# A two-layer attention and mixture-of-experts kernel: bf16 planning tables, maps partly loaded during the attention, keys first in its prologue

## What was changed

In `expert_ffn` the 16 map pieces get other steps: one instead of four falls before the routed experts, the rest are spread evenly. The waits for the last added rows leave the end of the stage and stand before the attention's first load of tokens. In `normed_attention` the prologue makes keys before queries, the scales of the first two batches in one go, the statistics of the other batches in later steps, and the spread of the first batch in two halves; three of the eight parts of the maps are loaded in the last batch's steps. In `routed_maps` the one-hot tables and the code of each pick are bf16, a pick's number is split into a group and a lane, its weight into three bf16 parts which are multiplied in a product of their own after the token numbers, and experts are picked in four pieces instead of two. The core of the diff:

```diff
-    MDENSE, DENSE_STEP, MSTEP = 4, 8, 6
-    MAP_AT = {2 + DENSE_STEP * i if i < MDENSE else DENSE + 2 + MSTEP * (i - MDENSE): i for i in range(MAPS)}
+    MDENSE, MSENT = 1, DENSE - 3
+    MAP_AT = {2 if i < MDENSE else MSENT + (NU - 6 - MSENT) * (i - 1) // (MAPS - 2): i for i in range(MAPS)}
...
+    def until_rows_sent(eng):
+        for q in range(2):
+            eng.wait_ge(core.rows_sent[q], 16 * ((NR + 1 - q) // 2))
+    core.until_rows_sent = until_rows_sent
...
@@ end of the expert step, on SyncE and again on GpSimd @@
-            for q in range(2):
-                eng.wait_ge(y_sent[q], 16 * ((NR + 1 - q) // 2))
...
@@ normed_attention @@
-    ITEMS_AT = {-17: ("X0", "X1"), -16: ("Q0",), -15: ("Q1",), -14: ("K1",), -13: ("K0",),
-                -6: ("q0a", "q1a"), -5: ("k1a",), -4: ("k0a", "V1"), -2: ("q0b", "q1b"),
-                -1: ("k1b", "V0"), 0: ("k0b",), 13: ("O0",), 14: ("O1",)}
+    ITEMS_AT = {-17: ("X0", "X1"), -16: ("K0",), -15: ("K1",), -14: ("Q0",), -13: ("Q1",),
+                -6: ("k0a", "k1a"), -5: ("q0a",), -4: ("q1a", "V1"), -2: ("k0b", "k1b"),
+                -1: ("q0b", "V0"), 0: ("q1b",), 13: ("O0",), 14: ("O1",)}
...
-    EARLIER = {(0, "k1a"): 1, (0, "k0a"): 1, (1, "X0"): 3, (1, "X1"): 3}
+    EARLIER = {(0, "K0"): 2, (0, "K1"): 3, (0, "Q0"): 2, (0, "Q1"): 2, (0, "k0a"): 4, (0, "k1a"): 4,
+               (0, "q0a"): 3, (0, "q1a"): 3, (1, "X0"): 3, (1, "X1"): 3}
+    LATER = {0: -2, 1: 2}
+    FIRST_LOW_AT = {-11: (0, 1), -9: (2,), -8: (3,)}
...
-    STATS_AT, SCALES = {-14: 4, -13: 8, -6: 12}, -6
-    NORMED = ("q0", "q1", "k1", "k0")
+    STATS_AT = {-5: range(4, 6), 0: range(6, 9), 1: range(9, 12), 2: range(12, 15), 3: range(15, 16)}
+    SCALES = {-5: slice(4, 6), 3: slice(6, 16)}
+    NORMED = ("k0", "k1", "q0", "q1")
+    HALF_SPREAD = {-13: slice(0, 2), -11: slice(2, 4)}
...
+            def other_tokens():
+                for b in range(2, B):
+                    eng.dma_start(X[:, BT * b:BT * (b + 1), :], kept(b)).then_inc(x_rest, 16)
+
+            def early_maps():
+
+                for n in ("V0", "V1", "k0b", "k1b", "q0b", "q1b"):
+                    is_freed(eng, (B - 1, n))
+                side_of = lambda part, k: core.maps[part, :, :, k, :].rearrange("e p n -> p e n")
+                eng.dma_start(r32(core.Ml03[:, 0, :, :]), side_of(1, 0)).then_inc(core.early_in, 16)
+                for k in EARLY:
+                    eng.dma_start(r32(core.Mh[:, k, :, :]), side_of(0, k)).then_inc(core.early_in, 16)
...
+            core.until_rows_sent(eng)
+            for b in range(2):
+                eng.dma_start(X[:, BT * b:BT * (b + 1), :], kept(b)).then_inc(x_first, 16)
+            for b in range(B):
+                eng.dma_start(dcT[:, :, DCA * b:DCA * (b + 1)],
+                              ctx_d[b, :, MAIN:S].rearrange("(k p) n -> p k n", p=P)).then_inc(dctx_in, 16)
+            norm_weights()
...
-            eng.wait_ge(x_first, 16)
-            scales(0, BT)
-            eng.sem_inc(first_scales, 1)
...
-            eng.wait_ge(x_second, 16)
-            scales(BT, 2 * BT)
+            eng.wait_ge(x_first, 2 * 16)
+            scales(0, 2 * BT)
             eng.sem_inc(all_scales, 1)
...
+            def spread_of(part_):
+                v = ss[:, H * part_.start:H * part_.stop]
+                w = [lw[:, i, H * part_.start:H * part_.stop] for i in range(3)]
+                eng.tensor_scalar(v, v, 1.0 / HD, 1e-6, ALU.mult, ALU.add).then_inc(vseq, c.inc())
+                rsqrt_steps(eng, vseq, c, v, *w)
+                eng.wait_ge(vseq, c.now)
+
             def over_spread(b):
 
                 eng.wait_ge(ss_done, 4 * (b + 1))
-                if b:
-                    eng.wait_ge(scaled, 4 * b)
-                eng.tensor_scalar(ss[:, :], ss[:, :], 1.0 / HD, 1e-6, ALU.mult, ALU.add).then_inc(vseq, c.inc())
-                rsqrt_steps(eng, vseq, c, ss[:, :], lw[:, 0, :], lw[:, 1, :], lw[:, 2, :])
-                eng.wait_ge(vseq, c.now)
+                eng.wait_ge(scaled, 4 * b)
+                spread_of(slice(0, 4))
                 eng.sem_inc(spread, 1)
 
+            def first_spread(part_):
+                eng.wait_ge(ss_done, part_.stop)
+                spread_of(part_)
+                if part_.stop == 4:
+                    eng.sem_inc(spread, 1)
...
@@ routed_maps @@
-                eng.dma_start(r32(Mh[:, :, e, :]), one(0, 0, KD)).then_inc(maps_in[e], 16)
-                eng.dma_start(r32(Ml03[:, 0, e, :]), one(1, 0, 1).rearrange("p k n -> p (k n)")).then_inc(maps_in[e], 16)
+                for k in (0, 3):
+                    eng.dma_start(r32(Mh[:, k, e, :]), one(0, k, 1).rearrange("p k n -> p (k n)")).then_inc(maps_in[e], 16)
...
+            eng.wait_ge(core.early_in, 3 * 16)
+            for e in range(1, E + IN_FLIGHT):
+                if e < E:
+                    maps_of(e)
+                if e >= IN_FLIGHT:
+                    eng.wait_ge(maps_in[e - IN_FLIGHT], 16 * LOADS)
+                    eng.sem_inc(maps_ready, 1)
...
             def entries():
+                eng.wait_ge(codes_made, CODES)
                 for j in range(PICKS):
-                    if j % NT == 0:
-                        eng.wait_ge(picks_made, j // NT + 1)
                     if j % CHUNK == 0:
                         eng.wait_ge(placed, j // CHUNK + 1)
-                    m = eng.matmul(EN[:, :], place[:, j, :], picked[:, j, :, :].rearrange("p c r -> p (c r)"),
+                    m = eng.matmul(EN[:, :], place[:, j, :], codes[:, j, :, :].rearrange("p c r -> p (c r)"),
                                    start=(j == 0), stop=(j == PICKS - 1))
                 m.then_inc(entry_done, 1)
+
+            def entry_weights():
+                eng.wait_ge(picks_made, 1)
+                for j in range(PICKS):
+                    m = eng.matmul(EW, place[:, j, :], picked[:, j, :, :].rearrange("p c r -> p (c r)"),
+                                   start=(j == 0), stop=(j == PICKS - 1))
+                m.then_inc(weights_done, 1)
...
-                eng.tensor_scalar(at_place[:, :], at_i[:, :], BLOCK - 1, None, ALU.bitwise_and).then_inc(vseq, c.inc())
-
-            def picks(k):
-                js = slice(k * NT, (k + 1) * NT)
-                eng.wait_ge(vseq, c.now)
-                eng.tensor_tensor(in_unit[:, js, :], unit_of[:, :].unsqueeze(1).to_broadcast([P, NT, NR]),
-                                  at_unit[:, js].unsqueeze(2).to_broadcast([P, NT, NR]),
+                eng.wait_ge(vseq, c.now)
+                eng.scalar_tensor_tensor(out=at_place[:, :], in0=at_unit[:, :], scalar=-float(BLOCK), in1=at_k[:, :],
+                                         op0=ALU.mult, op1=ALU.add).then_inc(vseq, c.inc())
+
+            def one_hots():
+                eng.tensor_tensor(in_unit[:, :, :], unit_of[:, :].unsqueeze(1).to_broadcast([P, PICKS, NR]),
+                                  at_unit[:, :].unsqueeze(2).to_broadcast([P, PICKS, NR]),
                                   ALU.is_equal).then_inc(vseq, c.inc())
                 eng.wait_ge(vseq, c.now)
-                eng.wait_ge((first_share, shared_out)[k], 1)
-                eng.tensor_tensor(picked[:, js, :, :], in_unit[:, js, :].unsqueeze(2).to_broadcast([P, NT, 2, NR]),
-                                  code_w[:, js, :].unsqueeze(3).to_broadcast([P, NT, 2, NR]),
-                                  ALU.mult).then_inc(picks_made, 1)
-                for j in range(k * NT, (k + 1) * NT, CHUNK):
-                    eng.tensor_tensor(place[:, j:j + CHUNK, :],
-                                      place_of[:, :].unsqueeze(1).to_broadcast([P, CHUNK, BLOCK]),
-                                      at_place[:, j:j + CHUNK].unsqueeze(2).to_broadcast([P, CHUNK, BLOCK]),
-                                      ALU.is_equal).then_inc(placed, 1)
+                eng.tensor_tensor(codes[:, :, 0, :], in_unit[:, :, :], group[:, :, :], ALU.mult).then_inc(codes_made, 1)
+                eng.tensor_scalar(codes[:, :, 1, :], in_unit[:, :, :], lane[:, 0:1], None, ALU.mult).then_inc(codes_made, 1)
+                for j in range(PICKS):
+                    e = eng.tensor_scalar(place[:, j, :], place_of[:, :], at_place[:, j:j + 1], None, ALU.is_equal)
+                    if j % CHUNK == CHUNK - 1:
+                        e.then_inc(placed, 1)
+
+            def share_split():
+
+                w = lambda i: share_parts[:, i, :]
+                eng.wait_ge(first_share, 1)
+                eng.wait_ge(shared_out, 1)
+                eng.tensor_copy(w(0), shares[:, :]).then_inc(vseq, c.inc())
+                eng.wait_ge(vseq, c.now)
+                eng.tensor_tensor(share_rest[:, :], shares[:, :], w(0), ALU.subtract).then_inc(vseq, c.inc())
+                eng.wait_ge(vseq, c.now)
+                eng.tensor_copy(w(1), share_rest[:, :]).then_inc(vseq, c.inc())
+                eng.wait_ge(vseq, c.now)
```

(110 more changed lines are left out.)

114 lines of the change are left out of this document (55 added, 59 removed).

## The program it belongs to

```python
x = x + tanh(g_xattn[0]) * _L0_xattn_ref(_layernorm(x), ctx, ...)
x = x + tanh(g_ffn[0])   * _L0_ffn_ref(_layernorm(x), ...)        # 16 experts, 4 chosen, and a shared one
x = x + tanh(g_xattn[1]) * _L1_xattn_ref(_layernorm(x), ctx, ...) # q and k normed by head, 16 extra keys
x = x + tanh(g_ffn[1])   * _L1_ffn_ref(_layernorm(x), ...)        # 8 experts, 2 chosen

def _L1_ffn_ref(x, gate_w, W, atoms, ...):
    logits = clip(xt @ gate_w.T, -50, 50)
    top_w, top_idx = top_k(logits, 2)
    rw = softmax(top_w)
...
    # map_e: 512 x 512, from W and a sparse difference of expert e
    # out[t] = sum over the two experts e of t: rw[t, e] * (map_e @ x_t)
```

## Where the time went without the edit

| | before |
|---|---|
| time, median of 3 runs | 2080.83 us (2076.03 to 2081.75) |
| the profiled execution | 2084.29 us, span 2082.4 us |
| PE, DVE busy over the span | 89%, 56% |
| ACT, POOL busy over the span | 45%, 46% |
| granted TensorE clock, mean | 0.951 |

### Profiler output for the unedited kernel

One profiled execution on the slowest core, in us unless ns is written; L12 is line 12 of the kernel. 1 busy time (PEld: TensorE's weight loads), 2 busy tenths in 40 slices (PEclk: granted clock), 3 DMA queues, 4 the chain that ended last, 5 costly groups with the idle time before them and its releaser, 6 DMA issues. The chain is left out here.

```text
span 2082.4 us, 38662 instructions
## 1 busy us (share of the span) xinstructions
PE 1848.3 (89%) x11487; PEld 1408.4 (68%) x11487; DVE 1175.3 (56%) x2617; ACT 927.6 (45%) x2627; POOL 961.6 (46%) x1011
## 2 busy tenths in 40 slices
PE   4588999999986999999999999995789999886992
PEld 1355665666554989999999998993456566555881
DVE  5566677777653776433333343334777777864445
ACT  4367776766652332233333333331366666641110
POOL 1487778876741056133333333332455555311561
PEclk9899999999988999999999999997899999986996
DMA  8578877787744438688999988544344454539657
GB/s 324 180 233 275 252 235 237 245 273 227 216 154 140 150 59 170 195 256 259 287 321 287 279 249 241 113 76 115 76 99 108 109 119 99 129 89 379 228 165 274
DMA packets 231727, 412.51 MB, mean 198 GB/s; under 512 B 45083, under 2 KB 119196, under 8 KB 226213
## 3 DMA queue, kind: packets, MB, share of 16 engines
q1 hardware_dynamic: 165164, 322.28, 49.6%
q0 software_dynamic: 30592, 62.08, 13.1%
q10 hardware_dynamic: 35776, 25.69, 4.3%
HBM read 211.97 MB, written 155.52 MB: 176 GB/s over the span
## 5 line engine op out<-in xcount | busy, mean ns | idle before, releaser
L705 ACT ACTIVATE a_P<-a_SC,a_nm 128x256 f32<-128x256 f32 x512 | 235.5, 472 | 130.5 <-DVE a_nm L607 129.7
L1223 POOL DMA_INDIRECT b_y_rows<-b_ysb,b_entry x79 | 124.5, 1575 | 339.2 <-ACT b_ysb L1371 183.2
L607 DVE TENSOR_REDUCE a_nm<-a_SC 128x2 f32<-128x512 f32 x256 | 164.6, 684 | 142.7 <-PE a_SC L838 142.7
L570 POOL TENSOR_TENSOR a_praw<-a_praw,a_phigh 128x704 f32<-128x704 f32 (+2 forms) x126 | 192.3, 1526 | 10.3
L1475 DVE TENSOR_TENSOR b_xl<-b_XT,b_xh 128x512 fp32r<-128x512 f32 x97 | 67.0, 691 | 220.3 <-ACT b_xh L1377 220.3
L849 PEld LDWEIGHTS a_T<-ident,a_P 128*128 128x128 f32 x1024 | 118.3, 144 | 78.1 <-issue 48.4
L849 PE MATMUL a_T<-ident,a_P 128*128 128x128 f32 x1024 | 144.6, 280 | 18.9 <-DVE a_PT L619 14.7
L568 POOL CAST a_phigh<-a_praw 128x704 fp32r<-128x704 f32 (+2 forms) x126 | 110.3, 876 | 100.1 <-DMA a_praw<-in_L_ffn_wd 32.0
L2202 ACT ACTIVATE c_P<-c_SC,c_nm 128x240 f32<-128x240 f32 x256 | 115.5, 456 | 76.7 <-DVE c_P L2074 76.7
L1481 DVE TENSOR_TENSOR b_al<-b_AT,b_ah 128x384 fp32r<-128x384 f32 x111 | 61.8, 556 | 153.7 <-ACT b_ah L1382 152.0
L1371 ACT ACTIVATE b_ysb<-b_Y 128x512 f32<-128x512 f32 x79 | 47.2, 598 | 225.4 <-PE b_Y L1318 209.9
(11 more groups left out here) (492 smaller groups left out, 4923.5 us busy)
## 6 DMA issues: line engine op xcount, KB each, us to landing
w_parts<-a_phigh SPq DMA_DIRECT2D x72, 352.0 KB, 3.6
w_parts<-a_praw SPq DMA_DIRECT2D x72, 352.0 KB, 3.8
b_wh<-w_parts SPq DMA_DIRECT2D x18, 1216.0 KB, 10.8
b_wl<-w_parts SPq DMA_DIRECT2D x18, 1216.0 KB, 14.7
c_q<-c_qT SPq DMA_DIRECT2D x64, 256.0 KB, 4.3
c_k<-c_kT SPq DMA_DIRECT2D x124, 128.0 KB, 2.4
b_wh<-w_parts SPq DMA_DIRECT2D x18, 704.0 KB, 5.9
b_wl<-w_parts SPq DMA_DIRECT2D x18, 704.0 KB, 8.7
```

The lines of the kernel that those rows point to most:

```text
L570: eng.tensor_tensor(raw[:, 0:k * m], raw[:, 0:k * m], r32(high[:, 0:k * m]), ALU.subtract).then_inc(plow_done, 1)
L607: eng.tensor_reduce(nm[:, g % 4, j, :], SC[j][:, :].rearrange("p (t k) -> p t k", t=BT), AX.X, ALU.max, negate=True).then_inc(topped, 1)
L705: e = eng.activation(Pr[:, i, t, :], SC[j][:, t * S:(t + 1) * S], ACT.Exp, bias=nm[:, g % 4, j, t:t + 1], accum_out=den[:, h, t:t + 1])
L1223: eng.indirect_dma_start(out=y_rows, out_offset=bass.IndirectOffsetOnAxis(ap=entry[:, r, 1:2].bitcast(U32), axis=0), in_=ysb[:, v % RING, ...
```

## Timing with the edit

New time over old: 1.0147, so slower.

| | before | after |
|---|---|---|
| time, median | 2079.65 us (8 runs) | 2110.24 us (2105.76 to 2114.97, 7 runs) |
| ratio of after to before | | 1.0147, 95% interval 1.0133 to 1.0160 |
| span of the profiled execution | 2082.4 us | 2111.0 us |
| PE, DVE busy over the span | 89%, 56% | 87%, 57% |

The change makes the kernel 30.6 us slower. The forecast was 2067 us, 14 us faster.

What follows compares the result with a forecast made beforehand. The prediction took two stretches in which TensorE waits, the last stage's plan and the attention's start, as what the change shortens: 9 us plus 5 us, map pieces nothing, together 14 us, giving 2067 us; range 2056 to 2076 us.

Steps and rivals of the forecast that it cites:

- the term for the start of the second attention: From the attention's first load to its first scores, 59 us: 8 us sooner, 3 us given back, a gain of 5 us.
- Sooner: Start of the attention: fewer statistics, one scales chain instead of two, keys without normalised tokens bring the scores 8 us sooner.
- Given back: In the attention, statistics moved out of its start fall between busy steps and cost 3 us.
- The plan: Last stage's plan: bf16 products hide behind the tables, token numbers 9 us earlier; 9 us gained in sum.
- the smaller selection pieces: In the last stage's plan: picking experts in smaller pieces gains about 1 us.
- The early maps: Three of eight map parts (6.3 MB, 16 us) load in the attention's last steps; earlier plan meets finished maps, gather not slower.
- The steps in which the experts' stage builds the map pieces: Moving three map pieces out of the experts' first part changes the time by nothing.
- The way to slower: Late statistics and reordered keys stall first attention steps some 10 us, weights' picks add 8 us: 2084 us; slower 0.04.
- The other half: In the last stage, the picks of the weights hold back the first maps by 8 us more.

## Afterwards

### Why the prediction was wrong

**The main cause is the new schedule of the second attention.** With the attention of before alone put back the kernel took 2077.3 us, 0.9995 of the time before; the changed one takes 1.0147 of it, so the schedule costs 31.6 us (26.7 us in the stretch of the two profiles that begins with the last added row of the expert step), while the forecast had it gain 5 us.

**The step that failed** is the term for the start of the second attention, "8 us sooner, 3 us of it given back where the statistics now fall between busy steps: 5 us". Both halves were wrong.

- *Sooner.* From the last added row to the first scores the kernel before took 69.1 us, the changed one 68.7: 0.4 us sooner. The forecast saw that keys start without the normalised tokens, and noted itself that the tokens' scales now stand behind the bias work, but gave that no price. In the traces the first projection closes 20.1 us behind the last added row instead of 26.2, and the tokens are normalised 26.1 us behind it instead of 19.0. Queries need those tokens, and scores need queries: 6 us won, 7 us lost.
- *Given back.* (A step is one pair of heads of a batch, eight steps to a batch.) The later work was priced at 3 us, without a look at who waits for it; that is what mattered. The first eight steps of the scores went from 50.8 to 71.1 us. The change does the norms of batch 1 two steps later, which the forecast did not price at all. So the last reader of a buffer, VectorE's operation on the low part of a norm, comes one step after ScalarE's copy of batch 2's projection into it. ScalarE stood at that copy four times, 25.4 us in all, with the next exponentials behind it. With only this delay undone the kernel took 2097.8 us, 11.6 us less by the ratios, of which its profile has 7.2 us in the first eight steps.
- *The statistics.* Moved back alone, with their scales left in step -5, they gave nothing (1.0146 of the time before against 1.0147): 8 us of VectorE's work in the first steps cost nothing there. With the norms on time as well, and the scales in step -7, they gave 10.6 us (2088.2 us), 8.4 of it in the first eight steps. With only the norms on time VectorE's scales for two tiles had held GpSimd for 4.6 us, with the last squares of batch 1 queued behind it, and ScalarE's first exponentials stood behind its own work on batch 1's first norm, which came the later for it. In the run with the statistics alone moved back GpSimd still waited 6.0 us for the scales. So whether the late norms hid that wait, or the scales were not early enough in that run, is not shown.
- *The rest.* Some 9 us (2088.2 against 2077.3 us, 1.0040 against 0.9995) belong to what no run undid alone: keys first, its joint scales, its halved spread and the earlier norms of batch 0. Putting back the order of the norms' parts against the other work of a step changed the time by nothing that shows (2096.2 us against 2097.8, and 2088.0 against 2088.2), though the 40 steps behind the first eight took 2.4 and 4.3 us less in the profiles. How the 9 us divide between these four stays open; by the profiles about half of them lie behind the first eight steps.

The Trainium skill, "PSUM — Partial Sum Buffer", section "Engine vs sequencer instructions", says that the queues of ScalarE, VectorE and GpSimd are strictly first in, first out. The trace agrees: the exponentials whose scores and maxima were there from 1518.8 us on started at 1522.0 us, after the copy ahead of them that had waited 7.45 us and ran at 1520.8.

**The plan was right in kind, and short in size.** The forecast had 9 us; the stretch from the first turned tile to the first map product went from 53.1 to 47.5 us, 5.6 us less. From the last operation of the selection to the token numbers it went from 21.5 to 13.1 us, 8.4 us less, where the forecast had 9. The 32 operations that build the place tables took 5.28 us, and most of the 32 products of the token numbers hid behind them. From the token numbers to the first turned row it takes 7.6 us instead of 7.3; the forecast said 8. The mis-sized term is the one on the smaller selection pieces, "about 1 us" of gain: four pieces of four tiles ran one behind the other on VectorE, each of some 2.8 us and 11.2 us in all, where the two pieces before took 6.5 us. They began 2.1 us sooner after the first turned tile, and the last operation came 23.9 us after it instead of 21.3. It is a loss of 2.6 us.

**The early maps fit the forecast, though no run takes them away.** The share of time in which the DMA engines were busy in the 12 us from the token numbers on fell from 1.05 to 0.83, and the stretch from the first map product to the end takes 167.3 us in both kernels.

**The steps in which the experts' stage builds the map pieces, priced at nothing, may cost something.** With those of before put back the ratio fell from 1.0147 to 1.0101, and with the attention of before as well from 0.9995 to 0.9982. The first pair says 9.6 us, the second 2.7 with overlapping intervals, and the last added row scatters by 7 us in three profiles with the old steps and by 13 us in seven with the new, so only the sign is likely.

**The way to slower** that the prediction named had two halves. Late statistics and reordered keys that stall the first steps were the right place, though the late norms, which it did not name, had as large a part in it (11.6 us by the ratios); it was priced at 10 us against 20 in those steps and 32 in all, and slower was given a chance of 0.04. It needed a look at which buffers the moved work frees. The other half, the picks of the weights holding back the first maps by 8 us more, did not come: the token numbers to the first turned row grew by 0.3 us. (By its own terms, 2067 and 10 and 8, that way ends at 2085 us, not 2084.)

### What to carry to other kernels

When work is moved to another step of a software pipeline, list the buffers that it is the last to read, and find the step in which the next writer of each is queued; if the move crosses that step, the writer's whole engine stops there. Price moved work by what stands behind it in its queue, not by its busy time alone. And where an undone part brings nothing, see in that run's profile whether the suspected wait is gone before the part is called harmless, and try it again with the other suspect undone too.

### What the runs showed of the hardware

The first gather of the last stage took GpSimd 4.10 us instead of 1.07 us before. VectorE's 4.05 us operation on 3744 elements from two SBUF inputs had started 0.9 us ahead of it, and the gathers behind it took 0.98 us again. It is 4.10 or 4.11 us in all nine profiles with the new plan. Here it cost little, as TensorE was busy with the weights' products until 1940.7 us and the second row's turn waited 0.3 us for its gather. The Trainium skill, "SBUF — State Buffer", section "SBUF: two separate sides", says that the pair of ports that VectorE and GpSimd share is an exclusive lock for the whole instruction, which a VectorE operation with two SBUF inputs takes only against a GpSimd operation that reads SBUF. The order of times agrees: the gather, 1.0 us long elsewhere, ended 0.9 us after VectorE's operation. No run takes that operation away, so that the lock is the cause is not shown.

The picks of the weights ran a little faster than a forecast by element count has it: 3744 bf16 elements in 4.05 us, 1.08 ns each, against 1.17 ns each for the 1248 fp32 elements of the kernel before (1.46 us).
